# Five engines' instructions for one channel put into another step order in a fused attention and long-convolution kernel

## What was changed

No instruction is added or taken out. Each engine's step lists the same parts in another order, and some parts move over the border of a step, so that they name a channel one later. On TensorE, K is projected before Q and no longer right beside it, `attend` of a channel stands at the end of the step in which its transposes are made, `project_out` follows `transposes` 0 and 1, and `transposes` 5, 6 and 7 follow each other. Waits are placed to suit: `next_k` now waits for the split input, the wait for the loads of `STACK` moves from `copy_q` to `copy_k`, and the second convolution's wait counts both halves of the split Q. SyncE issues the loads of `STACK` of one channel with no load of filters between them. GpSimd's list (cut below) is turned in the same way.

```diff
@@ -333,27 +333,27 @@
                              OUT[:, :, :]).then_inc(out_stored, 16)
 
             def step(n):
-                if begins(n - 4, 1):
-                    next_toeplitz(n - 4, 0)
-                if begins(n - 1, 2):
-                    next_xt(n - 1)
-                if begins(n - 2, 1):
-                    next_stack(n - 2, 0)
-                if begins(n - 2, 1):
-                    next_stack(n - 2, 1)
                 if begins(n - 2, 1):
                     next_stack(n - 2, 2)
+                if begins(n - 2, 1):
+                    next_stack(n - 2, 3)
                 if begins(n - 4, 1):
                     next_toeplitz(n - 4, 1)
-                if begins(n - 2, 1):
-                    next_stack(n - 2, 3)
-                if begins(n - 3, 1):
-                    next_x(n - 3)
                 if begins(n - 4, 1):
                     next_toeplitz(n - 4, 2)
+                if begins(n, 2):
+                    next_xt(n)
+                if begins(n - 3, 1):
+                    next_toeplitz(n - 3, 0)
+                if begins(n - 1, 1):
+                    next_stack(n - 1, 0)
+                if begins(n - 1, 1):
+                    next_stack(n - 1, 1)
+                if begins(n - 2, 1):
+                    next_x(n - 2)
                 store(n - 5)
 
-            over_channels(sp, step, -1, 5)
+            over_channels(sp, step, 0, 5)
             sp.wait_ge(out_stored, 16 * N)
 
 
@@ -472,6 +472,7 @@
             def next_k(k):
                 if not exists(k):
                     return
+                pe.wait_ge(xts_ready, 2 * k + 2)
                 pe.wait_ge(v_ready, k)
                 project_T(A_bank[0], 1, k_done)
 
@@ -487,7 +488,7 @@
                         pe.wait_ge(x_ready, 3 * m + layer)
                     if layer == 1:
 
-                        last_q = 4 * m + 14
+                        last_q = 4 * m + 16
                         pe.wait_ge(qks_step, min(last_q, 4 * N) if isinstance(m, int) else last_q)
                     pe.wait_ge(xs_high, 3 * m + (layer + 1))
                     pe.wait_ge(txs_step[layer], 2 * m + 2)
@@ -510,34 +511,34 @@
 
             def step(n):
                 conv(n - 3, 0, 0)
-                scores(n - 1, 2)
                 scores(n - 1, 3)
-                attend(n - 2)
+                if begins(n, 1):
+                    next_k(n)
                 scores(n - 1, 4)
                 scores(n - 1, 5)
-                conv(n - 3, 0, 1)
                 if begins(n, 2):
                     next_q(n)
-                if begins(n, 1):
-                    next_k(n)
+                conv(n - 3, 0, 1)
+                transposes(n - 1, 0)
                 scores(n - 1, 6)
-                transposes(n - 1, 0)
                 transposes(n - 1, 1)
-                scores(n - 1, 7)
-                conv(n - 3, 1, 0)
                 project_out(n - 2)
-                conv(n - 3, 1, 1)
                 transposes(n - 1, 2)
                 transposes(n - 1, 3)
+                conv(n - 3, 1, 0)
+                scores(n - 1, 7)
                 if begins(n, 1):
                     values(n)
                 transposes(n - 1, 4)
+                conv(n - 3, 1, 1)
                 transposes(n - 1, 5)
-                conv(n - 3, 2, 0)
                 transposes(n - 1, 6)
                 transposes(n - 1, 7)
                 scores(n, 0)
                 scores(n, 1)
+                conv(n - 3, 2, 0)
+                attend(n - 1)
+                scores(n, 2)
                 conv(n - 3, 2, 1)
 
             over_channels(pe, step, 0, 3)
@@ -580,14 +581,14 @@
 
             def copy_q(n):
                 act.wait_ge(q_done, n + 1)
-                for c in range(4):
-                    wait(act, stack_loaded[c], 64 * n)
                 for q in range(Q):
                     nc.scalar.activation(QKS[:, 0, q, :], C_bank[0][:, q * L:(q + 1) * L], ACT.Identity,
                                          bias=bq_scaled[:, q:q + 1]).then_inc(q_ready, 1)
 
             def copy_k(n):
                 act.wait_ge(k_done, n + 1)
+                for c in range(4):
+                    wait(act, stack_loaded[c], 64 * n)
                 for q in range(Q):
                     nc.scalar.activation(QKS[:, 2, q, :], A_bank[0][:, q * L:(q + 1) * L], ACT.Identity,
                                          bias=bcol_sb[:, 1, q:q + 1]).then_inc(k_ready, 1)
@@ -655,36 +656,36 @@
                 nc.scalar.copy(U[:, :], C_bank[0][:, L:2 * L]).then_inc(u_ready, 1)
 
             def step(n):
-                x_high(n - 3, 0)
-                toeplitz_x_high(n - 3, 0)
-                copy_pt(n - 2, 6)
-                exps(n - 1, 0)
-                exps(n - 1, 1)
                 copy_u(n - 3, 0)
                 exps(n - 1, 2)
                 exps(n - 1, 3)
-                copy_v(n - 1)
-                copy_ao(n - 2, 0)
-                copy_ao(n - 2, 1)
-                toeplitz_x_high(n - 3, 1)
-                x_high(n - 3, 1)
+                if begins(n, 1):
+                    copy_k(n)
                 if begins(n, 1):
                     copy_q(n)
+                toeplitz_x_high(n - 3, 1)
+                exps(n - 1, 4)
+                copy_pt(n - 1, 0)
+                x_high(n - 3, 1)
+                exps(n - 1, 5)
+                copy_pt(n - 1, 2)
+                exps(n - 1, 6)
+                copy_u(n - 3, 1)
+                copy_pt(n - 1, 3)
+                exps(n - 1, 7)
                 toeplitz_x_high(n - 3, 2)
-                if begins(n, 1):
-                    copy_k(n)
-                copy_pt(n - 1, 0)
-                exps(n - 1, 4)
-                copy_u(n - 3, 1)
-                exps(n - 1, 5)
-                exps(n - 1, 6)
-                copy_pt(n - 1, 2)
-                copy_pt(n - 1, 3)
-                x_high(n - 3, 2)
-                exps(n - 1, 7)
                 copy_pt(n - 1, 4)
                 copy_pt(n - 1, 5)
+                x_high(n - 3, 2)
+                toeplitz_x_high(n - 2, 0)
+                copy_pt(n - 1, 6)
                 copy_u(n - 3, 2)
+                exps(n, 0)
+                x_high(n - 2, 0)
+                copy_ao(n - 1, 0)
+                copy_v(n)
+                copy_ao(n - 1, 1)
+                exps(n, 1)
 
             over_channels(act, step, 0, 3)
 
@@ -854,45 +855,45 @@
                                                    ALU.mult, ALU.add).then_inc(x1_ready, 1)
 
             def step(n):
-                maxima(n - 1, 5)
-                image(n - 3, 0)
-                attention_low(n - 2, 0)
-                inverse(n - 1, 3)
-                x_low(n - 3, 1)
-                attention_low(n - 2, 1)
-                if begins(n, 1):
-                    split_low(n, 0)
-                maxima(n - 1, 6)
-                if begins(n, 1):
-                    split_low(n, 1)
-                copy_pt(n - 1, 1)
-                maxima(n - 1, 7)
-                image_low(n - 3, 1)
-                inverse(n - 1, 4)
-                residual(n - 2)
-                inverse(n - 1, 5)
-                statistics(n - 2)
-                inverse(n - 1, 6)
-                image(n - 3, 1)
-                centre(n - 2)
-                x_low(n - 3, 2)
-                inverse(n - 1, 7)
-                normalised(n - 2)
-                image_low(n - 3, 2)
-                x_low(n - 2, 0)
-                maxima(n, 0)
-                maxima(n, 1)
-                copy_pt(n - 1, 7)
-                image(n - 3, 2)
-                maxima(n, 2)
                 maxima(n, 3)
                 image_low(n - 2, 0)
-                inverse(n, 0)
                 inverse(n, 1)
+                attention_low(n - 1, 1)
+                maxima(n, 4)
                 inverse(n, 2)
-                maxima(n, 4)
-
-            over_channels(dve, step, 0, 3)
+                maxima(n, 5)
+                inverse(n, 3)
+                if begins(n + 1, 1):
+                    split_low(n + 1, 1)
+                if begins(n + 1, 1):
+                    split_low(n + 1, 0)
+                image(n - 2, 0)
+                copy_pt(n, 1)
+                x_low(n - 2, 1)
+                maxima(n, 6)
+                residual(n - 1)
+                inverse(n, 4)
+                inverse(n, 5)
+                statistics(n - 1)
+                maxima(n, 7)
+                image_low(n - 2, 1)
+                inverse(n, 6)
+                centre(n - 1)
+                inverse(n, 7)
+                image(n - 2, 1)
+                x_low(n - 2, 2)
+                copy_pt(n, 7)
+                maxima(n + 1, 0)
+                normalised(n - 1)
+                image_low(n - 2, 2)
+                maxima(n + 1, 1)
+                inverse(n + 1, 0)
+                x_low(n - 1, 0)
+                maxima(n + 1, 2)
+                attention_low(n, 0)
+                image(n - 2, 2)
+
+            over_channels(dve, step, 1, 2)
 
 
         @block.gpsimd
```

(25 more changed lines are left out.)

## The computation

```python
# layer 0, for each of the 64 channels (x: 256 x 256, 8 heads of 32)
q, k, v = x @ Wq + bq, x @ Wk + bk, x @ Wv + bv
p = softmax(q @ k.T / sqrt(32) + (pair @ Wpb + bpb))     # per head, 256 x 256
x = layernorm(x + (p @ v) @ Wo + bo) * gamma + beta
# layers 1 to 3, for each channel c with its own filters hx, hy (256 taps)
h = sin(freq * (z @ w1 + b1)); h = sin(freq * (h @ w2 + b2)); h = sin(freq * (h @ w3 + b3))
hx, hy = (h @ wo) * decay                                # one set of weights for X, one for Y
x = irfft2(rfft2(x) * rfft2(outer(hx, hy)))[:256, :256] + x * bias[c]
```

## Where the time went without the edit

| | before |
|---|---|
| median of 3 runs | 1450.02 us |
| profiled execution, its own time | 1448.43 us |
| span of the profile | 1446.6 us |
| TensorE (PE) busy | 1355.0 us, 94% |
| VectorE (DVE) busy | 1204.9 us, 83% |
| ScalarE (ACT) busy | 1159.4 us, 80% |
| GpSimd (POOL) busy | 1129.1 us, 78% |
| mean granted TensorE clock | 0.967 |

### Its profile

How to read it: one execution, slowest core, us unless ns; L and a number is a source line. 1 busy time by engine, 2 the same in 40 slices (tenths; PEclk the granted TensorE clock), 3 DMA queues, 4 the chain that set the end, 5 groups by cost and what they waited for, 6 DMA issues and landing times.

```text
span 1446.6 us, 47793 instructions
## 1 busy us (share of the span) xinstructions
PE 1355.0 (94%) x12336; PEld 1230.7 (85%) x12336; DVE 1204.9 (83%) x4322; ACT 1159.4 (80%) x3687; POOL 1129.1 (78%) x1925
## 2 busy tenths in 40 slices
PE   4545899999999999999999999999999999999996
PEld 1212799999999999999999999999999999999985
DVE  3301699999999999999999999999999999999984
ACT  1213888888888888888888888898888988888882
POOL 0001688888898888988889888889888898888983
PEclk8865999999999999999999999999999999999998
DMA  9987688898888888888988889888888888888873
GB/s 357 360 278 227 154 175 186 183 183 189 178 185 186 182 186 182 181 188 183 183 189 175 189 183 184 188 176 186 183 183 189 180 182 185 182 187 181 180 155 51
DMA packets 187237, 276.11 MB, mean 191 GB/s; under 512 B 24144, under 2 KB 126416, under 8 KB 185168
## 3 DMA queue, kind: packets, MB, share of 16 engines
q1 hardware_dynamic: 184672, 272.13, 84.0%
q10 hardware_dynamic: 2544, 3.74, 0.9%
HBM read 122.09 MB, written 19.46 MB: 98 GB/s over the span
## 4 chain that ended last, share of the span: by engine, by line
PE 88%; DMA 7%; POOL 2%; ACT 1%; issue 1%; SPq 1%; DVE 1%; ACTq 0%; POOLq 0%; DVEq 0%
PE C_bank L207 19%; PE T_bank L433 15%; PE C_bank L212 11%; PE S_bank L409 9%; PE A_bank L448 8%; PE A_bank L421 6%; PE C_bank L228 6%; PE A_bank L228 6%; PE A_bank L460 6%; DMA pair_sb<-in_pairT 6%; PE A_bank L384 1%; PE C_bank L384 1%; POOL PR L947 1%; SPq L239 1%; ACT PR L610 1%
## 5 line engine op out<-in xcount | busy, mean ns | idle before, releaser
L947 POOL TENSOR_SCALAR PR<-PR,inv_sum 128x256 f32<-128x256 f32 x1024 | 510.9, 516 | 122.6 <-DVE inv_sum L798 119.7
L610 ACT ACTIVATE PR<-PR,neg_max 128x256 f32<-128x256 f32 x1024 | 511.1, 505 | 20.7 <-DVE neg_max L789 15.2
L789 DVE CUSTOM_DVE_ANT_0 PR<-S_bank,PB 128x256 f32<-128x256 f32 x1024 | 380.7, 417 | 111.8 <-DMA PB<-pb_dram 67.1
L433 PE MATMUL T_bank<-ident_sb,PR 128*128 128x128 f32 x2048 | 269.9, 274 | 4.0 <-POOL PR L947 2.1
L207 PE MATMUL C_bank<-TXS,XS 128*128 128x256 f32 x1152 | 262.1, 317 | 7.6 <-ACT XS L648 6.2
L207 PE MATMUL C_bank<-TYS,US 128*128 128x256 f32 x1152 | 254.7, 311 | 3.2 <-ACT U L655 2.9
L433 PEld LDWEIGHTS T_bank<-ident_sb,PR 128*128 128x128 f32 x2048 | 229.0, 141 | 8.5 <-POOL PR L947 7.0
L624 ACT COPY PT<-T_bank 128x512 f32<-128x512 f32 x384 | 213.2, 590 | 24.5 <-PE T_bank L433 24.5
L409 PE MATMUL S_bank<-STACK 128*128 128x256 f32 x1024 | 194.7, 302 | 9.8 <-DVE neg_max L789 8.1
L610 ACT ACTIVATION_READ_ACCUMULATOR PR<-PR,neg_max 128x1 f32 x1024 | 197.3, 193 | 0.0
L207 PEld LDWEIGHTS C_bank<-TXS,XS 128*128 128x128 f32 x1152 | 176.9, 192 | 9.6 <-issue 8.6
(11 more groups left out here) (69 smaller groups left out, 2653.3 us busy)
## 6 DMA issues: line engine op xcount, KB each, us to landing
STACK<-QKS SPq DMA_DIRECT2D x1016, 128.0 KB, 2.4
TP<-filters_dram SPq DMA_DIRECT2D x192, 256.0 KB, 5.0
pair_sb<-in_pairT SPq DMA_DIRECT2D x16, 2048.0 KB, 10.3
XT<-in_xT SPq DMA_DIRECT2D x64, 256.0 KB, 5.5
XR<-in_x SPq DMA_DIRECT2D x64, 256.0 KB, 4.7
out<-OUT SPq DMA_DIRECT2D x64, 256.0 KB, 4.9
pb_dram<-pb_stage ACTq DMA_DIRECT2D x64, 32.0 KB
W<-in_w SPq DMA_DIRECT2D x4, 256.0 KB, 12.9
```

What stands on the lines that cost most here:

```text
L433: last = nc.tensor.transpose(T_bank[h % 2][:, j * L + b * P:j * L + (b + 1) * P], PR[:, h, b, j * P:(j + 1) * P], ident_sb[:, :])
L610: nc.scalar.activation(PR[:, h, b, :], PR[:, h, b, :], ACT.Exp, bias=neg_max[:, h, b:b + 1], scale=-1.0, accum_out=row_sum[:, h, b:b + 1]) ...
L789: nc.vector.tensor_tensor_reduce(out=PR[:, h, b, :], in0=S_bank[h % 2][:, b * L:(b + 1) * L], in1=PB[:, h, b, :], scale=-1.0, scalar=3.0e3 ...
L947: nc.gpsimd.tensor_scalar(PR[:, h, b, :], PR[:, h, b, :], inv_sum[:, h, b:b + 1], 1.0, ALU.mult, ALU.mult).then_inc(norm_done, 1)
```

## A guess before measuring

The prediction took TensorE to bound the loop and summed 1450 + 16 (wait at transpose 7) + 2 (changes between transposes and other matmuls) - 3 (filling and end) = 1465 us, between 1450 and 1481 us.

## On the chip

The kernel now needs 2.4% more time.

The kernel after took 1487.30 us (median of 4 runs, 1485.88 to 1488.64) against 1451.55 us (median of 4 runs) for the kernel before: a ratio of 1.0241, with a 95% interval of 1.0200 to 1.0281, or some 35 us more. TensorE's granted clock is 1.00 in both loops, the level of 2.4 GHz.

A forecast was written before the change was run, and what follows sets the result against it.

The forecast's parts named there:

- TensorE bounds the loop, so the order can only add there.: Loop, 200 to 1400 us: TensorE waits 0.3 us in all, so reordering shortens no matmul; gains only at filling or end.
- The place: transpose 7 waits for the copy of head 5.: In each channel, transpose 7 waits until ScalarE has copied head 5 from their shared bank; only transpose 6 lies between.
- head 7's other path: Scores, maximum, exponent, inverse, GpSimd's product: shortened to about 4 us of TensorE work, possibly adding a little to transpose 7's wait.
- The size, 0.26 us per channel or 16 us.: Idle TensorE at transpose 7: copy and hand-overs need 0.7 us, head 6 covers 0.44 us; 63 channels give 16 us.
- the 0.1 us set for the two hand-overs: Estimate for passing to ScalarE's copy of head 5 and back, added to 0.60 us of copy.
- 2 us for one more change between transposes and other matmuls.: TensorE in the loop: one more such switch in each channel, about 2 us more in all.
- 3 us back at the filling and the end.: Before 200 us and after 1400 us: 3 us gained, the last channel's attention being done a little earlier.

## Review

### Why the prediction missed the size

The main cause of the 35 us is a new wait of TensorE in each channel, at the transposes of head 7: 0.33 us of idle and 0.21 us of matmul time that nothing covers behind it, 0.54 us in all or some 33 us. The new order sets the transposes of heads 5, 6 and 7 in a row; 5 and 7 share a bank, and ScalarE must copy head 5 out of it in between. The new order also brings the scores of head 7 to 4.2 us ahead of its transposes, from 8.4 us before, while VectorE's inverse for head 7 still stands behind 1.3 us of layernorm work, so that GpSimd's product of head 7, and the filter part that GpSimd makes after it, come late. Copy and product ended 0.09 us apart (703.05 and 703.14 us). With the inverse early the kernel took 1483.3 us, with transpose 5 moved away 1490.0 us, with both 1470.7 us, and with the transposes of head 7 behind two scores 1483.2 us; with the inverse early and head 7's transposes behind the scores it took 1462.7 us, and TensorE's matmuls waited no more.

- *TensorE bounds the loop, so the order can only add there.* Right: 0.3 us of waits before, 19.1 us after, and a channel went from 19.99 to 20.61 us on average.
- *The place: transpose 7 waits for the copy of head 5.* Right as one of two causes. With the inverse early, the trace names that copy as the releaser 58 times. But head 7's other path, which the prediction let "add a little", ended last in the measured kernel by the trace, and moving transpose 5 away, which gives the copy time, gave nothing back.
- *The size, 0.26 us per channel or 16 us.* This is the step that failed: it measured 0.54 us, or 33 us. The copy with its hand-overs took 0.76 us (0.02, 0.59 and 0.14 us), not 0.70 us, so 0.33 us of idle; the 0.1 us set for the two hand-overs, for which the prediction named no row, measured 0.16 us. The term that was missing altogether is what a break of the stream costs behind it: behind the idle time, four transposes added 0.65 us instead of 0.44 us. A row of matmuls runs at the spacing of its matmuls only as long as it isn't broken. The Trainium skill, "TensorE: Matmul & The Clock Gate", section "Single matmul latency", gives an isolated bf16 matmul of N columns a latency of (398 + N)/2.4 ns at full clock, so 166 ns on top of its columns; the trace here shows 0.21 us for float32 transposes, a little more.
- *2 us for one more change between transposes and other matmuls.* Mis-placed and too small, and a price for which the prediction named no row. The separate transposes keep 0.44 us for four. What grew are the projections, 0.14 us per channel or 9 us, and why is open: with scores set between Q and K in the kernel before, both stayed at 1.37 us.
- *3 us back at the filling and the end.* Wrong for the end and not shown for the filling. The fourth Q projection starts 2.6 us earlier (176.14 against 178.78 us), but it starts at 181.87 us where only the scores of head 6 were moved in the kernel before, and at 185.80 us where only transpose 7 was moved in the kernel after. From the last Q projection on, the kernel after takes 4.8 us more. There, TensorE's granted clock was 0.66 in the last 10 us but one, part of it at the level of 1.2 GHz, where before it was 1.00, and a pair of convolution matmuls took 0.43 us instead of 0.22 us; right ahead of the first slow ones TensorE had stood 1.79 us. Why the clock falls earlier than before stays open.

With the measured sizes a channel takes 0.54 + 0.14 - 0.05 = 0.63 us more; the 0.05 us is what the kernel before already lost on average, over its shorter channels. The trace has 37.5 us over 60 channels, 0.62 us each; less 2.6 us at the filling and with 4.8 us at the end that is the difference of the spans, 39.7 us.

### What to carry to other kernels

When TensorE is never idle, judge a new order by the shortest gap that it leaves between a bank's last writer and its next one: the gap must cover hand-over, copy and hand-over back (0.76 us here), and a missed gap cost the idle time plus 0.2 us here. The releaser that a profile names is only the one that came last; look for others that end at nearly the same time, because removing one of the pair gained next to nothing here. A wait that goes at one instruction may turn up at the next one that hangs on the same late producer, so follow the producer's queue to its end before a gain is counted.

### What the hardware showed that was not expected

Breaking TensorE's stream for about 0.3 us at full granted clock cost about 0.2 us more than the gap: four transposes added 0.65 us instead of 0.44 us, and behind a shorter gap of 0.13 us a pair of convolution matmuls 0.48 us instead of 0.24 us. Most of that is not a longer run of the matmuls: four transposes in an unbroken stream also take 0.60 us from first start to last end, of which 0.16 us lies under the instructions ahead. The way from VectorE's inverse to GpSimd took 0.19 us (702.02 to 702.21 us), from GpSimd's product to TensorE 0.05 us, and from ScalarE's copy to TensorE 0.14 us. Twelve projection matmuls took 1.41 us in the new order and 1.36 us in the old one without any wait in the records, spread evenly over the twelve (0.118 against 0.113 us each).
